# Rounding moved to ScalarE, Wo's evictions ahead of the sums, earlier divisions and a direct last add in an attention and feed-forward kernel

**Profile.** The page is one execution under the profiler, slowest core; times in us unless marked ns, Lnnn a source line. Parts: engine busy times, 40 slices in busy tenths (PEclk is TensorE's granted clock), DMA queues, the critical chain, the costliest instruction groups (busy, mean ns, idle before and its releaser), DMA issues.

```text
span 1514.8 us, 25870 instructions; the slowest of 8 cores (1504.0 to 1514.8 us)
## 1 busy us (share of the span) xinstructions
PE 1304.6 (86%) x6976; PEld 602.8 (40%) x6976; DVE 1120.1 (74%) x1605; ACT 906.5 (60%) x1124; POOL 77.3 (5%) x111
## 2 busy tenths in 40 slices
PE   1499995999998999999999888899899699889964
PEld 0244442444444444444444333344344244334422
DVE  2366743778888888888888776748899799979950
ACT  1143333898888888888988895444445345345410
POOL 2000000000000000000000000110000000000000
PEclk9999997999999999999999999999999799999977
DMA  9975625143424342523324443785556366554633
GB/s 189 230 223 171 200 92 94 30 82 67 82 54 82 54 81 54 95 54 81 68 44 82 85 151 85 132 160 153 136 170 174 112 186 169 163 143 144 163 90 77
DMA packets 109929, 178.07 MB, mean 118 GB/s; under 512 B 44848, under 2 KB 56112, under 8 KB 106960
## 3 DMA queue, kind: packets, MB, share of 16 engines
q1 hardware_dynamic: 93840, 127.85, 30.5%
q0 software_dynamic: 15952, 48.57, 18.7%
HBM read 156.52 MB, written 50.59 MB: 137 GB/s over the span
## 4 chain that ended last, share of the span: by engine, by line
PE 50%; DVE 15%; issue 13%; ACT 11%; DMA 9%; DVEq 1%; ACTq 0%; SPq 0%; POOL 0%; POOLq 0%
PE pss L538 11%; PE ps L628 10%; PE ps L599 10%; ACT eb L696 9%; PE psv L554 8%; DMA out<-xtile 6%; PE ps L614 3%; DVE m L828 2%; PE psp L486 2%; DVE FT L912 2%; DVE FT L911 2%; DVE FT L908 2%; DMA xtile<-x 2%; PE psp L498 1%; PE psk L518 1%
## 5 line engine op out<-in xcount | busy, mean ns | idle before, releaser
L696 ACT ACTIVATE eb<-pss 128x1024 bf16<-128x1024 f32 (+3 forms) x640 | 551.6, 897 | 89.5 <-PE pss L538 52.9
L538 PE MATMUL pss<-qh,k 112*128 112x512 bf16 (+3 forms) x1280 | 355.7, 347 | 50.4 <-ACT eb L696 35.5
L828 DVE TENSOR_TENSOR m<-m,eb 128x1024 bf16<-128x1024 bf16 (+2 forms) x528 | 312.7, 592 | 86.3 <-ACT eb L696 64.6
L554 PE MATMUL psv<-eb,v 128*128 128x512 bf16 (+3 forms) x1280 | 340.8, 347 | 0.2 <-ACT eb L696 0.2
L628 PE MATMUL ps<-W2C,HQ 128*128 128x512 bf16 x1024 | 246.2, 396 | 44.9 <-DVE HQ L916 41.7
L599 PE MATMUL ps<-xg,W1C 128*128 128x512 bf16 x1024 | 235.4, 384 | 0.0
L710 ACT ACTIVATE FT<-ps,b1t 128x512 f32<-128x512 f32 x128 | 86.8, 687 | 215.7 <-PE ps L599 164.7
L538 PEld LDWEIGHTS pss<-qh,k 112*128 112x128 bf16 x1280 | 109.2, 97 | 234.4 <-issue 191.8
L628 PEld LDWEIGHTS ps<-W2C,HQ 128*128 128x128 bf16 x1024 | 102.2, 101 | 179.2 <-issue 68.6
L554 PEld LDWEIGHTS psv<-eb,v 128*128 128x128 bf16 x1280 | 116.8, 97 | 88.5 <-issue 3.5
L599 PEld LDWEIGHTS ps<-xg,W1C 128*128 128x128 bf16 x1024 | 101.6, 99 | 125.2 <-issue 8.1
(11 more groups left out here) (84 smaller groups left out, 1239.6 us busy)
## 6 DMA issues: line engine op xcount, KB each, us to landing
W1C<-w1bf SPq DMA_DIRECT2D x128, 256.0 KB, 3.8
W2C<-w2bf SPq DMA_DIRECT2D x128, 256.0 KB, 2.9
xtile<-x SPq DMA_DIRECT2D x32, 512.0 KB, 5.7
out<-xtile SPq DMA_DIRECT2D x16, 512.0 KB, 6.0
k<-kst SPq DMA_DIRECT2D x16, 512.0 KB, 6.6
r<-rd SPq DMA_DIRECT2D x16, 512.0 KB, 4.9
w1bf<-w POOLq DMA_DIRECT2D x16, 512.0 KB, 5.6
w2bf<-w POOLq DMA_DIRECT2D x16, 512.0 KB, 5.6
```

The costliest lines, as they stand in the source:

```text
L538: ins = e.matmul(PSS[:, x.u % 2, c, 0:x.w], K[0:112, kt, key:key + 128], QH[0:112, x.h % 2, x.g * 512 + x.off:x.g * 512 + 512], start=True ...
L554: ins = e.matmul(PSV[:, x.grp % 2, x.off:512], VT[:, (x.h // 2) % 2, x.chunk + 16 * c, at:at + 128], EB[:, x.u % EBN, c, 0:x.w], start=(x. ...
L696: e.activation(EB[:, u % EBN, :, 0:x.w], PSS[:, u % 2, :, 0:x.w], AF.Exp, scale=SCALE96).then_inc(s_sex, 1)
L828: ins = e.tensor_tensor(m[:, :, x.off:512], m[:, :, x.off:512], eb, ALU.max)
```

**Old kernel.**

| What | Before |
| --- | --- |
| median time | 1517.27 us |
| profiled execution, its own time / span of its slowest core | 1516.31 / 1514.8 us |
| spans of the 8 cores | 1504.0 to 1514.8 us |
| TensorE busy (slowest core) | 1304.6 us, 86% |
| VectorE busy | 1120.1 us, 74% |
| ScalarE busy | 906.5 us, 60% |
| VectorE rounding L905, mean of one | 685 ns |
| ScalarE first Gelu L718, 128x1024, mean of one | 1140 ns |
| ScalarE output eviction L733, mean of one | 1021 ns |
| TensorE busy from 1060 to 1080 us | 12.76 of 20 us |

**Computes.**

```python
xn = layernorm(x)
# attention, 16 heads: 64 plain and 32 rotary dimensions, keys and values from a 256 wide latent
q, k = concat(q_c, rope(q_r)), concat(k_c, rope(k_r))
scores = causal(q @ k.T / sqrt(96));  e = exp(scores - max)
attn = (e / (e.sum() + exp(lobo_log))) @ v @ Wo
# feed-forward, fix(x) rounds to multiples of 1/256
h = fix(xn @ w1 + b1)
h = fix(pwlin_gelu(h))          # 33 breakpoints on [-4, 4], linear between them
out = x + attn + fix(h @ w2 + b2)
```

**Modification.** VectorE's addition of `ROUND` to a step's sums (L905) is done by ScalarE instead, one step later in program order, ahead of that step's two Gelus. Wo's tiles of a step come before its `ew` in the common order. The division of a head's output moves from unit 38 to unit 33 of the next head, and the last head's from step 2 to step 1 of the last stage. Of the last output pair, ScalarE evicts only half 0; VectorE adds the bias to half 1 straight from PSUM, before half 0, and the stores follow that order.

```diff
 def ffn_steps():
             yield ("h", g, 0, j)
+            if g == 0 and 4 <= j < 10:
+                for t in range(3 * (j - 4), min(3 * (j - 4) + 3, 16)):
+                    yield ("wo", 0, 0, t)
             yield ("ew", g, 0, j)
             if j >= 2:
                 pend.extend([(g, 0, 2 * j - 4), (g, 0, 2 * j - 3)])
-            if g == 0 and j < 10:
-                for t in range(3 * (j - 4), min(3 * (j - 4) + 3, 16)):
-                    if t >= 0:
-                        yield ("wo", 0, 0, t)
-            else:
+            if g or j >= 10:
                 yield from pop(4 if g else 5)
...
-    cgel = sb("cgel", [128, 2], F32)
+    cgel = sb("cgel", [128, 3], F32)
...
 def act_prog(e):
                     e.wait_ge(s_t2, k)
                     if k >= 3:
                         e.wait_ge(s_fhq, k - 2)
+                    t = FT[:, (k - 1) % 3, :]
+                    e.activation(t, t, AF.Identity, bias=cgel[:, 2:3]).then_inc(s_rnd, 1)
                     e.activation(FT[:, 5 + q, :], FT[:, 3 + q, :], AF.Gelu, bias=cgel[:, 0:1])
...
-                for half in range(2):
+                for half in range(2 if P < 7 else 1):
...
 def dve_prog(e):
+        e.memset(cgel[:, 2:3], ROUND)
...
-            if u >= 40 and u % 40 == 38 and u < NU:
+            if u >= 40 and u % 40 == 33 and u < NU:
                 normalise(u // 40 - 1)
...
-                if k == 2:
+                if k == 1:
                     normalise(15)
...
-                if k < 64:
-                    e.wait_ge(s_t2, k + 1)
-                    e.tensor_scalar(t, t, ROUND, None, ALU.add).then_inc(s_rnd, 1)
...
-                for half in range(2):
-                    e.wait_ge(s_oev, 2 * P + half + 1)
+                for half in (0, 1) if P < 7 else (1, 0):
+                    src = FO[:, half, :]
+                    if P == 7 and half:
+                        e.wait_ge(s_omm, 256)
+                        e.wait_ge(s_oadd[1], 112)
+                        src = PS[:, 3072:4096]
+                    else:
+                        e.wait_ge(s_oev, 2 * P + half + 1)
                     vhz(e, e.tensor_tensor(
-                        two(FO[:, half, :]), two(FO[:, half, :]),
+                        two(FO[:, half, :]), two(src),
...
 def pool_prog(e):
-            for half in range(2):
+            for n, half in enumerate((0, 1) if P < 7 else (1, 0)):
                 t = 4 * (P // 2) + 2 * half
-                e.wait_ge(s_of, 2 * P + half + 1)
+                e.wait_ge(s_of, 2 * P + n + 1)
```

**Effect.** The edit saved 1.6% of the run time.

The changed kernel took 1494.91 us (median), the kernel before 1518.01 us beside it: a ratio of 0.9837, 95% interval 0.9814 to 0.9860, so about 24 us faster. Each median is over four executions, one of which ran in the chip's slower state (1660.4 us after, 1554.2 us before); the ratio leaves those two out. The profiled execution took 1495.5 us; the slowest core's span was 1494.0 us (before 1514.8).

The account below looks back on a forecast made before the run. It took VectorE's step in the last stage (7.02 us against TensorE's 6.90) as the limit to lift. Gains of 12 + 4 + 7 + 1 + 8 = 32 us, a little held back for new waits, gave 1488 us, range 1474 to 1503.

Parts of the forecast that it names:

- VectorE falls behind TensorE in each step, and TensorE pays at the group ends: Last stage: VectorE starts a step every 7.02 us against TensorE's 6.90, costing TensorE 41.7 us of waits for HQ.
- Four stalls of 7 to 9 us, about 31 us, stay: Last stage's group ends: HQ of a group's last step needs the next step's chain, so about 31 us of waits remain.
- 12 us of waits and 4 us of slow matmuls: Last stage: 12 us gained from fewer HQ waits, plus 4 us for matmuls run at a lower clock after stalls.
- 7 us at the start of the stage: Last stage's start: waits for OB (4.1 us) and qc_all (2.8 us) vanish; with the slow tile after them, 7 us gained.
- 1 us at the end: Kernel's end: VectorE's add straight from PSUM hides one eviction, 1 us gained.
- 8 us in attention from dividing a head's output five units earlier: Attention: the earlier division lets the maxima catch up; of TensorE's 20.4 us of waits for the merged maximum, 8 us gained.
- The feared way to slower: Last three groups: VectorE waits for ScalarE's rounding and Gelus, about 8 us a step instead of 7; 1545 us, slower chance 0.04.

**Why the prediction was right, and which term of it was mis-sized.**

The change made the kernel 1.6% faster (ratio 0.9837, 0.9814 to 0.9860), 1494.9 us against a forecast of 1488 in a range of 1474 to 1503. The main cause is VectorE's time per step in the last stage. With only the rounding put back on VectorE the kernel took 1507.9 us (ratio 0.9946), and the time from the first to the last W2 product went from 453.2 to 471.0 us. With one unused VectorE operation of 0.69 us added to each step instead, while ScalarE still rounded, it took 1514.8 us and 477.6 us. About two thirds of the gain (some 16 of 24 us, by the ratios) hang on those 0.7 us a step.

- **VectorE falls behind TensorE in each step, and TensorE pays at the group ends.** Right. A VectorE step went from 7.02 to 6.40 us (the forecast said about 6.3), below TensorE's 6.90. At the boundary of the second and third groups the wait of 5.12 us for the last HQ but one became 1.06 us.
- **Four stalls of 7 to 9 us, about 31 us, stay.** Right: 30.8 us of waits for HQ are left on the slowest core, by boundary 5.7, 8.4, 8.3 and 8.4 us in three waits each, where they were 7.3, 12.0, 11.5 and 10.9 us. By the program, HQ of a group's last step is finished only within the next step, however short VectorE's step is. ScalarE's rounding is on that chain: from the end of the sums' eviction to HQ it took about 7.3 us at that boundary before and 8.0 us after, since VectorE now waits for the second Gelu there. The forecast had put the rounding about where the old one stood; at that boundary this was 0.7 us too kind.
- **12 us of waits and 4 us of slow matmuls.** Nearly right in sum, 13.9 us off the time from the first to the last W2 product, but not in its parts. 41.7 us less the 31 that were to stay is 10.7, not 12; the slowest cores' waits for HQ fell by 10.9 us. On one core compared with itself (core 5, 468.3 to 452.7 us), the idle time before W2 products fell by 8.6 us, from 44.8 to 36.2, and TensorE's busy time by the other 7.0 us, from 423.4 to 416.5: the slow products were priced too low. Behind the wait of 5.12 us the granted clock was 0.50 (1.2 of 2.4 GHz) and eight products took 3.57 us; behind the 1.06 us that replaced it the clock was 1.00 and eight took 1.89 us. Over the whole stretch core 5's granted clock rose from 0.95 to 0.97. Counted with the other edits in place, the moved rounding took 17.8 us off this stretch (471.0 to 453.2 us); that the change as a whole took off less means that the other edits cost 3.9 us here.
- **7 us at the start of the stage**, from the waits for OB (the buffers into which ScalarE evicts Wo's tiles) and for qc_all (the divided output of attention) and from a slow tile of Wo. Slightly low: from the first W1 product to the first Wo product it took 3.1 us less and Wo itself 5.9 us less, 9.0 us together. With Wo's tiles put back behind the sums in the order, Wo took 7.4 us longer, with a wait of 5.0 us for OB, and the kernel 1497.2 us.
- **1 us at the end**, from adding straight from PSUM. Right by the stage time, 1.4 us from the last W2 product to the end; it was not tried alone. VectorE's add straight from PSUM took 1.23 us, as from SBUF (1.22), and ran beside ScalarE's one eviction. The Trainium skill, page "VectorE: DVE Perf Modes", section "The perf-mode tier table (the rule you actually need)", has a float32 `tensor_tensor` in the same mode from SBUF and from PSUM; the trace agrees.
- **8 us in attention from dividing a head's output five units earlier.** This is the step that failed. The 16 us of waits for the merged maximum did vanish, but the division takes 3.63 us of VectorE wherever it stands, and five units earlier it stands ahead of the next eviction of keys or values, for which TensorE then waited 12.3 us. Attention, from the first to the last scores, went from 655.5 to 654.7 us. With these divisions put back where they were, and all else changed, attention took 654.7 us too and the kernel 1491.6 us, no difference that can be told. That the waits are real, only traded, was shown by leaving out fifteen sixteenths of the division: attention fell to 638.1 us. The forecast had asked what stands behind the division at its old place and not what would stand behind it at the new one.

The terms were 12, 4, 7, 1 and 8 us, 32 in all, and the stage times say 13.9 for the first two, then 9.0, 1.4 and 0.8, 25.1 in all. The mean span fell by 24.1 us: 0.7 us came off the gap behind attention, and the first scores came 1.8 us later on the mean of the cores, in a part that the change hardly touches. In the profiled executions of the other runs they came 1.8 to 5.2 us earlier than in the changed kernel's, so this is scatter. The slowest core also had a wait of 5.6 us for W2C, the W2 weights that a DMA brings, against 0.9 us on the slowest core before; on six of the eight cores it was 1.7 to 2.7 us, and its cause stays open.

The feared way to slower, VectorE waiting for ScalarE and taking 8 us a step, did not come about: VectorE waited 14.3 us in 28 waits for the second Gelu over the W2 products, and made that up inside the 0.5 us a step that it now has to spare. The Trainium skill, page "Perfetto Trace Analysis", section "Optimizing Scalar/DVE Operations", says that an operation either engine can do may be moved to ScalarE when VectorE is saturated, though a VectorE performance mode is faster at it. The trace agrees on both counts: the rounding took 685 ns on VectorE and 1140 ns on ScalarE, and moving it still paid.

**What to carry to other kernels.**

When two engines' times per step are within a few per cent (here 7.02 and 6.90 us), a small operation moved off the longer one can be worth more than the difference of the two steps says (0.12 us in each of 64 steps is 7.7 us, and some 16 us were gained), because the lag gathers over a group and is paid as a stall plus slow matmuls behind it; what stays is the latency of one chain per boundary (here 8.0 us), which a shorter step on its own did not remove. When a long operation is moved on an in-order engine, list what will queue behind it at the new place before counting the wait at the old one as gained. Compare stage lengths, not only waits: 16 us of waits vanished in attention, and the stage was as long as before.

**What the runs showed of the hardware that was not expected.**

- Cutting the attention divisions to one sixteenth removed 13.1 us of TensorE's waits (three kinds for keys and values, one for the maximum), and attention became 16.6 us shorter on the mean of the cores. The listed waits said less than the operation cost. TensorE's own busy time in attention fell too, from 600.7 to 596.7 us on the mean of the six cores whose traces hold all its products (1 to 5 and 7), which is about the rest; why those products ran faster was not tried.
- A ScalarE operation of 1140 ns follows the one before it after about 1.04 us (1184.24, 1185.28 and 1186.32 us in the changed kernel), so three in a row cost less than three durations.
